# Moving the weight splits of the attention from GpSimd to ScalarE and VectorE

**Profiler page.** How to read it: one execution, slowest core, us unless ns; L and a number is a source line. 1 busy time by engine, 2 the same in 40 slices (tenths; PEclk the granted TensorE clock), 3 DMA queues, 4 the chain that set the end, 5 groups by cost and what they waited for, 6 DMA issues and landing times. The chain is left out here.

```text
span 1528.6 us, 25646 instructions
## 1 busy us (share of the span) xinstructions
PE 1292.5 (85%) x8910; PEld 1059.4 (69%) x8910; DVE 1010.9 (66%) x2687; ACT 808.0 (53%) x1922; POOL 476.2 (31%) x578
## 2 busy tenths in 40 slices
PE   4999999999996039889999917889999999996786
PEld 3777777777776038889999905677777777874564
DVE  5787888777775314445555445777788788785565
ACT  3566666666652115546666514456555556653663
POOL 3733223332221430012222144424224322223474
PEclk9999999999996559999999958899999999998897
DMA  8420000000003134645666321100000000000001
GB/s 168 133 98 1 4 12 1 2 2 2 1 1 118 56 100 159 228 171 209 217 218 217 108 89 49 35 1 19 12 1 22 9 1 1 2 1 11 8 26 51
DMA packets 58870, 97.96 MB, mean 64 GB/s; under 512 B 25316, under 2 KB 48376, under 8 KB 52760
## 3 DMA queue, kind: packets, MB, share of 16 engines
q1 hardware_dynamic: 46136, 52.69, 11.0%
q0 software_dynamic: 8816, 42.96, 8.0%
q10 hardware_dynamic: 3792, 0.67, 0.3%
HBM read 83.99 MB, written 19.45 MB: 68 GB/s over the span
## 5 line engine op out<-in xcount | busy, mean ns | idle before, releaser
L734 POOL TENSOR_TENSOR att_probs<-att_probs,att_rsum 128x384 f32<-128x384 f32 x320 | 216.7, 698 | 587.1 <-DVE att_rsum L988 586.5
L836 ACT ACTIVATE att_probs<-att_s,att_negmax 128x256 f32<-128x256 f32 (+3 forms) x512 | 264.4, 526 | 179.7 <-DVE att_negmax L983 179.7
L1227 PE MATMUL att_ring<-ident,att_probs 128*128 128x128 f32 x1280 | 177.9, 281 | 21.8 <-DVE att_z_lo L965 9.9
L1674 PE MATMUL ex_y<-g_w,ex_a 128*128 128x256 f32 x736 | 190.8, 382 | 0.0
L1227 PEld LDWEIGHTS att_ring<-ident,att_probs 128*128 128x128 f32 x1280 | 137.6, 141 | 65.4 <-issue 36.3
L1576 ACT ACTIVATE ex_a<-ex_h,g_small 128x256 f32<-128x256 f32 x184 | 87.1, 473 | 180.6 <-PE ex_h L1661 178.6
L1612 DVE TENSOR_TENSOR ex_w_lo<-g_w,ex_w_hi 128x512 fp32r<-128x512 f32 x92 | 101.9, 1109 | 102.3 <-ACT ex_w_hi L1568 98.8
L1244 PE MATMUL att_ring<-att_pT,att_v 128*64 128x256 f32 (+1 forms) x1536 | 156.4, 354 | 0.0
L848 ACT ACTIVATE att_pT<-att_ring 128x512 f32<-128x512 f32 (+1 forms) x192 | 98.1, 554 | 82.7 <-PE att_ring L1227 82.7
L1661 PE MATMUL ex_h<-ex_t_hi,ex_w_hi 128*128 128x256 f32 x368 | 137.4, 373 | 2.3 <-DVE ex_t_lo L1606 2.3
L1674 PEld LDWEIGHTS ex_y<-g_w,ex_a 128*128 128x128 f32 x736 | 128.2, 192 | 10.3
(11 more groups left out here) (300 smaller groups left out, 3017.6 us busy)
## 6 DMA issues: line engine op xcount, KB each, us to landing
g_w<-in_L_ffn_fc_w SPq DMA_DIRECT2D x16, 1024.0 KB, 7.3
ex_rows<-sent_rows SPq DMA_DIRECT2D x23, 256.0 KB, 5.8
made_rows<-ex_y SPq DMA_DIRECT2D x23, 256.0 KB, 2.4
x_sb<-in_x SPq DMA_DIRECT2D x4, 512.0 KB, 5.9
out<-x_sb SPq DMA_DIRECT2D x4, 512.0 KB, 2.9
sent_rows<-in_x SPq DMA_DIRECT2D x1, 1792.0 KB, 24.4
c_rows<-in_ctx SPq DMA_DIRECT2D x3, 512.0 KB, 5.3
g_small<-small_rows SPq DMA_DIRECT2D x8, 134.0 KB, 5.8
```

The lines of the kernel that those rows point to most:

```text
L734: pool.tensor_tensor(prob_tile(j, h), prob_tile(j, h), rsum[:, j, h:h + 1].to_broadcast([P, width[j]]), ALU.mult).then_inc(pool_norm_ready, 1)
L836: act.activation(prob_tile(j, h), s_ps[i % 2][:, h, 0:width[j]], ACT.Exp, bias=negmax[:, j, h:h + 1], accum_out=sums[:, j, h:h + 1], scale ...
L1227: last = pe.transpose(bank_of("T", n, q)[:, P * s:P * s + P], prob_tile(j, h)[:, P * t:P * t + P], m.ident[:, :])
L1674: last = pe.matmul(y_ps[j % 2][:, i, :], a_sb[:, n % RING, cols], raw2[:, j % 2, s, :], start=(s == 0 and i == 0), stop=(s == NF - 1), ski ...
```

**Starting point.**

| what | before |
|---|---|
| median of 3 runs | 1531.79 us |
| the profiled execution, and its span | 1530.32 us, 1528.6 us |
| PE, DVE, ACT, POOL busy | 1292.5, 1010.9, 808.0, 476.2 us |
| first attention: one ScalarE `hi` of a unit, one VectorE `lo` with GpSimd idle | 1.06 us, 1.22 us |
| one GpSimd split (V or O unit): `hi`, `lo` | 1.89 us, 2.34 to 3.21 us |
| two normalised-row instructions at 14.06 us, with GpSimd idle | 0.74 us |
| VectorE's idle time before the first row maximum (32.42 us) | 1.75 us |
| mix instruction at 903.85 us, and the same at 909.85 us | 2.12 us, 0.48 us |
| two normalising instructions of VectorE, item 0 of the second attention at 938.57 us | 0.62 us |
| VectorE's idle time before `q_lo` of the second prologue | 3.71 us |
| PE and DVE busy in 70 to 84 us (items of the first attention) | 13.77 and 10.92 of 14 us |
| PE and DVE busy in 966 to 984 us (items of the second) | 14.36 and 14.86 of 18 us |

**Computes.**

```python
def attn(xn, ctx, W_Q, W_K, W_V, W_O):      # 16 heads of 64; layer 0 has biases, layer 1 none
    q, k, v = xn @ W_Q, ctx @ W_K, ctx @ W_V
    s = where(allowed, q @ k.T / 8, masked) # layer 0 causal, layer 1 |i - j| <= 128
    return softmax(s) @ v @ W_O
x = x + attn(layernorm(x), ctx, ...)        # L0, causal
x = x + moe(layernorm(x), ...)              # 8 experts, top 2, gelu, 256 -> 1024 -> 256
x = x + attn(layernorm(x), ctx, ...)        # L1, banded
x = x + adapters(layernorm(x), ...)         # base plus one of 8 adapters per 256 tokens
```

**Change tried.** GpSimd no longer splits any unit. ScalarE makes `hi` and VectorE makes `lo` of units 3 and 4 in the prologue, and of units 5, 6 and 7 at the ends of items 0, 1 and 2. Everyone who waited for GpSimd's semaphore waits for VectorE's.

```diff
@@ wait_unit
-            if i < EARLY:
-                eng.wait_ge(unit_dve, i + 1)
-            else:
-                eng.wait_ge(unit_pool, i - EARLY + 1)
+            eng.wait_ge(unit_dve, units.index((kind, half)) + 1)
@@ sync
-                    sp.wait_ge(unit_pool, len(units) - EARLY)
+                    sp.wait_ge(unit_dve, len(units))
@@ gpsimd
-                def split_unit(i):
...
-                    pool.tensor_tensor(hi, raw, over, ALU.mult).then_inc(unit_step, 1)
-                    pool.wait_ge(unit_step, done + 1)
-                    pool.tensor_tensor(lo, raw, as_f32(hi), ALU.subtract).then_inc(unit_pool, 1)
...
-                if first:
-                    root_of(0)
-                    split_unit(3)
-                else:
-                    split_unit(3)
-                    root_of(0)
-                split_unit(4)
+                root_of(0)
...
-                    if n < 3:
-                        split_unit(n + 5)
@@ scalar
                     if n == 0 and i == 0:
-                        act.wait_ge(unit_pool, 2)
+                        act.wait_ge(unit_dve, 5)
...
                 if returning:
                     k_of(0)
-                    unit_hi_of(2)
+                    for i in range(2, 5):
+                        unit_hi_of(i)
...
                 if returning:
                     for unit in range(TPB):
                         v_of(unit)
+                else:
+                    unit_hi_of(3)
+                    unit_hi_of(4)
                 for n in range(N):
...
                     for q in t_of[0] + t_of[1]:
                         turn_of(n, q)
+                    if n < 3:
+                        unit_hi_of(n + 5)
@@ vector
                 if not returning:
                     k_of(0)
                     unit_lo_of(2)
-                q_of(0)
+                    q_of(0)
+                unit_lo_of(3)
+                unit_lo_of(4)
+                if returning:
+                    q_of(0)
...
                     for q in t_of[0] + t_of[1]:
                         turn_of(n, q)
+                    if n < 3:
+                        unit_lo_of(n + 5)
```

More of the change, by code:

```diff
@@ L502, in attention @@
     units = [(K, 0), (Q, 0), (V, 0), (V, 1), (O, 0), (Q, 1), (K, 1), (O, 1)]
-    EARLY = 3
     which = {Q: 0, K: 1, V: 2}
@@ L580, in attention @@
             unit_loaded[:2] = kept.loaded
-        unit_hi, unit_dve, unit_step, unit_pool = sem("unit_hi"), sem("unit_dve"), sem("unit_step"), sem("unit_pool")
+        unit_hi, unit_dve = sem("unit_hi"), sem("unit_dve")
         bias_ready, bo_added = sem("bias_ready"), sem("bo_added")
@@ L623, in wait_unit @@
         def wait_unit(eng, kind, half):
-            i = units.index((kind, half))
-            if i < EARLY:
-                eng.wait_ge(unit_dve, i + 1)
-            else:
-                eng.wait_ge(unit_pool, i - EARLY + 1)
+            eng.wait_ge(unit_dve, units.index((kind, half)) + 1)
         def unit_halves(i):
@@ L709, in _ @@
             def _(pool):
-                one, scale = (m.consts[:, i:i + 1] for i in range(2))
-                def split_unit(i):
[L714 to L718, removed]
-                        pool.wait_ge(unit_step, done + 1)
[L720 to L724, removed]
-                    pool.tensor_tensor(hi, raw, over, ALU.mult).then_inc(unit_step, 1)
-                    pool.wait_ge(unit_step, done + 1)
-                    pool.tensor_tensor(lo, raw, as_f32(hi), ALU.subtract).then_inc(unit_pool, 1)
                 def norm_of(n, i):
@@ L795, in unit_hi_of @@
                 def unit_hi_of(i):
-                    act.wait_ge(unit_loaded[i], 16 * KD)
+                    act.wait_ge(unit_loaded[i], 16 * (1 if units[i][0] == O else KD))
                     hi, _ = unit_halves(i)
```

**Estimate beforehand.** Serial VectorE chains were taken to bound both prologues, and TensorE the items, waiting for VectorE's copies in the second attention's items 0 to 2. Gains 5.4 + 7 + 5 - 1 = 16 gave 1515.5 us, range 1509 to 1523.

**Outcome.** New time over old: 0.9877, so faster.

The changed kernel takes 1515.28 us (median of 4 runs, 1510.44 to 1517.66) against 1533.24 us (median of 4 runs, 1530.34 to 1537.09): a ratio of 0.9877, interval 0.9843 to 0.9912, or 18.0 us less: 1.2%, and clear of the noise. The profiled execution took 1510.44 us, its span is 1508.7 us. It was the fastest of the four, so lengths read from traces show where time went, and their sum can be a few us off the difference of the medians.

The account below looks back on a forecast made before the run.

Parts of the forecast that it names:

- First prologue: Before the first Q: 7.5 us of stretched VectorE instructions, about 6.3 passing through, 0.9 lost to new halves, net 5.4 gained.
- Second prologue: On the chain to Q: stretched mix and 128x4 instructions give back 7 us; new lo halves fit VectorE's idle time.
- Items of the second attention: Items 0 to 2: splits stretch VectorE's normalising and TensorE waits for a copy; net 5 us gained.
- Items of the first attention: TensorE is busy 13.77 of 14 us despite the splits: nothing comes back, extra VectorE work may cost 1 us.
- The sum: Both prologues and both attentions' items together: 5.4 + 7 + 5 - 1 = 16 us gained, so 1515.5 us.
- The strongest way to the other side: New halves hold TensorE in eight to ten places, weight loads bind prologues: 20 us lost, 12 gained, about 1540; slower 0.02.

**Why the prediction was right, and which of its terms were off.**

The forecast was 1515.5 us, in a range of 1509 to 1523; measured were 1515.28 us against 1533.24. The mechanism and its places were right. That the time came within 0.2 us has some luck in it: the forecast took 16.3 us off a median of 1531.79, and 18.0 us were gained on one of 1533.24.

**Main cause, shown.** A GpSimd split is made of `tensor_tensor` instructions on SBUF, and VectorE's `tensor_scalar`, `tensor_tensor` and `scalar_tensor_tensor` instructions with all operands in SBUF that started inside one stood still until it ended, whatever their own size. Taking the splits off GpSimd took these waits off both prologues and off three items of the second attention. With the full change kept, and idle GpSimd instructions of 128 x 1024 put back into the prologues, for whose results nobody stood waiting, the kernel took 1523.97 us; with the same idle work cut into pieces of 128 x 128 it took 1515.68 us. That pair shows the hold for the prologues. For the items it is read from the trace: two normalising instructions fell from 4.36 to 0.73 us, and with the items' units moved alone the three items of the second attention took 86.57 us in place of 90.73. The page "SBUF — State Buffer" of the Trainium skill, section "SBUF: two separate sides", describes the port pair that the two engines share as an exclusive lock and not a split of bandwidth: of a GpSimd instruction and a VectorE instruction that has two SBUF inputs (against a GpSimd instruction that reads SBUF) or runs in a mode with two ports, whichever starts first has the pair for its whole instruction, and the other is blocked. The traces agree for GpSimd's `tensor_tensor`, with 2.31 us for a 128x4 instruction beside a whole one and 0.42 us beside a piece. They differ for GpSimd's `tensor_scalar`: beside it VectorE's `tensor_scalar` kept its length, in a form that was held beside `tensor_tensor` (0.37 us each against 4.46 us for two; the rows are in the last section), and there the measurement decides.

- **First prologue: said 7.5 us of stretching, of which 6.3 pass, less 0.9 for the new `lo` halves.** Right: Q's `hi` half starts 6.7 us earlier (29.20 to 22.48) and the first exponential 6.0 us earlier (33.86 to 27.86), so the new halves cost 0.7. The net was put at 5.4, 0.6 too low.
- **Second prologue: said 7 us, with the new halves hidden in VectorE's idle time before `q_lo`.** Right in both: from the start of the second attention to its first transposed rows the trace has 13.49 us in place of 20.44, and Q's `hi` half followed the first `uT_hi` by 6.35 us, against 6.48 before (911.09 - 904.74, 926.89 - 920.41).
- **Items of the second attention: said net 5 us.** Measured 4.5 (86.23 us in place of 90.73 up to the fourth `z_hi`). The gain was to be 3.5 in each of two items and 1.9 in the other, less the new work; TensorE's wait did not vanish but moved, from 3.47 us ahead of the transposes to 2.84 ahead of the product with W_O, since VectorE's chain of normalising, copy, new `lo` half, mix and maxima is still the longer one there.
- **Items of the first attention: said nothing to win, 1 us to lose.** The direction was right. From Q's `hi` half to the third `z_hi` the trace has 58.09 us in place of 56.39, so 1.7 us are lost, of which 0.7 are the two halves ahead of the first maximum, and 1.0 remain for the three in the items. VectorE's normalising stood outside GpSimd's splits there, and the maxima and copies beside them, which read PSUM, had their usual length, so the splits had cost nearly nothing.
- **The sum.** The edited stretches give 5.0 + 6.95 + 4.5 = 16.5 us where 16.4 were summed. The remaining 1.5 us up to the measured 18.0 are not explained by the edited code. In unchanged code between the third `z_hi` and the second attention the two profiled executions differ by 3.7 us, at a granted clock of 0.92 before and 0.93 after, and kernels with the same code there had from 809.8 to 814.4 us. A profiled execution also lies up to 4.8 us off its kernel's median, so 1.5 us cannot be placed.
- **The strongest way to the other side was said to be that the new halves each hold TensorE while weight loads bind the prologues, for 1540 us.** The prologues shrank by 6 and 7 us with the loads as they were. The hold came once about as feared and stayed small: in item 0 of the first attention TensorE now waits 1.78 and 0.50 us for exponentials (0.51 in all before), and a wait of 1.67 us a little later went down to 0.37.

Moving only the prologue's two units gave 1519.3 us, and moving only the items' three gave 1524.5, against 1533.16 beside them; the two gains, 13.9 and 8.7 us, add up to 4.6 more than the full change's 18.0. For the second the edited stretches account for 1.9 us only. Another 4.6 us lie in unchanged code, where TensorE was busy 697.0 us in place of 701.4 for the same matmuls, and 2.8 us are the distance of the profiled execution before from its median. Why the clock granted in that code differs from kernel to kernel stays open.

**What to carry to other kernels.**

Work that is moved to an idle GpSimd isn't always free when VectorE has instructions from SBUF to SBUF beside it. It depends on the instructions of both, so don't assume it: read the durations of the same VectorE instruction with and without GpSimd running, and add the excess wherever it lies on a serial chain. Two cures were measured here: give the work to ScalarE and VectorE (1.06 and 1.22 us a unit, against 1.89 and 2.34 on GpSimd), or, if it has to stay, cut GpSimd's instruction into short pieces and see that nobody waits for their later end. When an experiment makes something longer, look for waits on it that were harmless at the old length.

**What the runs showed of the hardware that was not expected.**

- Cutting costs GpSimd time: eight pieces of 128 x 128 took 2.94 to 4.87 us where one unhindered instruction of 128 x 1024 took 1.89. The time of the pieces has the gaps between them in it, and any turn that VectorE took there.
- Whoever starts first wins: unit 1's `lo` half took 2.91 us where GpSimd had started at 20.28 and VectorE's at 20.39, and 1.21 us with VectorE at 20.40 and GpSimd at 20.48, where GpSimd's took 2.89. A shift of 0.2 us decided which engine paid.
- Not every VectorE instruction on SBUF is held. Statistics of one SBUF tensor aren't: the second line, of the kernel before, lies inside GpSimd's instruction of 905.77 to 908.17 us and has its usual length. A reciprocal of 128x2 at 54.35 us took 0.15 us, inside a GpSimd `tensor_tensor` of 54.20 to 54.95 us. Nor was `uT_lo` held, with one operand in PSUM (1.29 us for two).

```profile
905.77 2.40 POOL L727 TENSOR_TENSOR att_w_lo<-att_probs,att_w_hi 128x1024 fp32r<-128x1024 f32 x1
906.00 0.43 DVE L1035 BATCH_NORM_STATS2 bn<-x_sb 128x6 f32<-128x256 f32 x1
```

- Not every GpSimd instruction holds VectorE. At the start of the experts in the kernel before, four GpSimd `tensor_scalar` instructions run one behind the other, and VectorE's `tensor_scalar` instructions beside them, of the same 128x256 form as the normalised rows that took 4.46 us for two in the first prologue, take 0.37 us each; only the first of the five had started before GpSimd's. All eight traces have this. They do not say why the two GpSimd instructions differ. Times on GpSimd are rough in a profile, but the 5.79 us are far longer than the 1.85.

```profile
472.53 5.79 POOL L290 TENSOR_SCALAR g_u<-x_sb,mv,in_e_r 128x256 f32<-128x256 f32 x4 [14.96 <-DVE in_e_t L365]
472.34 1.85 DVE L290 TENSOR_SCALAR g_u<-x_sb,mv,in_e_r 128x256 f32<-128x256 f32 x5
```

- The change leaves a remainder: GpSimd's own normalising is a `tensor_tensor` too, and beside it VectorE's two normalising instructions at 927.12 us of the kernel after take 1.22 us in place of 0.62. No run measured what that costs over the 32 items.

- The page "SBUF — State Buffer" of the Trainium skill, section "A bandwidth-pool intuition that's wrong (but worth ruling out)", expects that an instruction is blocked and not slowed in proportion to the traffic. The pair of runs agrees: equal traffic cost 8.7 us in whole instructions and 0.4 us in pieces (1523.97 and 1515.68 against 1515.28, medians of separate batches).
